# Tables rounded with no mask, a fifth pair of table buffers, and one more table looked up by products

### Which function is being tuned?

```python
e = stack([tbl_f[ids[:, f]] for f in range(26)], axis=1)   # 512 x 26 x 128
combined = concatenate([e, dense[:, None, :]], axis=1)     # 27 slots
z = einsum('bfd,bgd->bfg', combined, combined)[:, triu_i, triu_j]   # 351 pairs
h = relu(concatenate([z, dense], 1) @ W_top1 + b_top1)     # 479 -> 512
h = relu(h @ W_top2 + b_top2)                              # 512 -> 256
y = h @ W_top3                                             # 256 -> 1
```

### What was edited?

The mask and the buffers upper go. ScalarE copies the loaded table itself into table_hi as float32r (`round_table`), and VectorE subtracts table_hi, read as float32, from the table. The ring of table_hi and table_lo gets a fifth pair. Feature 7 (1250 rows) is looked up by products for tiles 2 and 3 (unit 7, 256 columns, all hots by VectorE), and no longer gathered for them. ScalarE makes only chunk 5 of units 0 to 6. Nine warm-up products instead of twelve; loads, hots, copies and turns are reordered. The declarations of upper and of its semaphore are left out below; eight columns of indentation are cut.

```diff
 I16 = mybir.dt.int16
-U32 = mybir.dt.uint32
 F32R = mybir.dt.float32r
-HIGH_BITS = 0xFFFFF000
 ALU = mybir.AluOpType
...
 UNITS = [((1, 8), 0), ((9, 10), 0), ((18, 19), 0), ((20, 22), 0), ((25,), 0),
- ((0,), 1), ((2,), 1)]
+ ((0,), 1), ((2,), 1), ((7,), 2)]
 FRONT = sum(first == 0 for _, first in UNITS)
-CHUNKS = [8, 8, 8, 8, 8, 10, 10]
+CHUNKS = [8, 8, 8, 8, 8, 10, 10, 10]
 LOOKED_UP = [f for fs, _ in UNITS for f in fs]
...
 SLOT_OF = [FEATURES] + LOOKED_UP + [f for f in range(FEATURES) if f not in LOOKED_UP]
-BY_ACT = [[5], [5, 7], [5, 7], [5, 7], [5], [5], [5]]
+BY_ACT = [[5], [5], [5], [5], [5], [5], [5], []]
 BY_DVE = [[c for c in range(n) if c not in cs] for n, cs in zip(CHUNKS, BY_ACT)]
...
 SPLITS = [1, 0] + list(range(2, TABLES))
-RAWS, TABLE_RING, RING_DVE, RING_ACT = 3, 4, 6, 2
-WARM_UP = 12
+RAWS, TABLE_RING, RING_DVE, RING_ACT = 3, 5, 6, 2
+WARM_UP = 9
 HALF = CHUNKS[0] // 2 * DIM
...
 gram = gram_pair[:, 0, :, :]
-pairs = upper[0][0:J * R, 0:S * PLACES].rearrange("p (s q) -> p s q", s=S)
-zt = [upper[1][0:PLACES, S * J * R * b:S * J * R * (b + 1)].rearrange("p (s j r) -> p s j r", s=S, j=J)
+zt_at, pairs_at, h1_at, late_end = [PAIR * SLOTS * R + n for n in (0, 2 * S * J * R, 2 * S * J * R + S * PLACES,
+                                                                  2 * S * J * R + S * PLACES + N1)]
+assert late_end <= raw_end[-1]
+zt = [raws[0:PLACES, zt_at + S * J * R * b:zt_at + S * J * R * (b + 1)].rearrange("p (s j r) -> p s j r", s=S, j=J)
       for b in range(2)]
-h1 = upper[0][:, S * PLACES:S * PLACES + N1].rearrange("p (c m) -> p c m", c=C1)
+pairs = raws[0:J * R, pairs_at:h1_at].rearrange("p (s q) -> p s q", s=S)
+h1 = raws[:, h1_at:late_end].rearrange("p (c m) -> p c m", c=C1)
 h2 = whole.rearrange("p (c t m) -> p c t m", c=C2, t=TILES)
...
     if t == TILES - 1:
-        sizes = [4, 4, 3, 3, 1]
+        sizes = [4, 3, 3, 3, 1]
     else:
...
     load_table(3)
-    sp.dma_start(dense_t[:, :, :, :], dense).then_inc(dense_loaded, 16)
-    for u in range(2, len(UNITS)):
-        load_id_rows(sp, u)
+    load_id_rows(sp, 2)
     load_table(4)
     load_table(5)
+    load_id_rows(sp, 3)
+    load_table(6)
+    load_id_rows(sp, 4)
+    load_table(7)
+    sp.dma_start(dense_t[:, :, :, :], dense).then_inc(dense_loaded, 16)
+    load_table(8)
+    load_id_rows(sp, 5)
+    load_id_rows(sp, 6)
+    load_id_rows(sp, 7)
+    load_table(9)
+    load_table(10)
+    load_table(11)
     sp.dma_start(w1p_sb[:, :, :], w1_pairs).then_inc(weights_loaded, 16)
     sp.dma_start(w1d_sb[:, :], w1_dense).then_inc(weights_loaded, 16)
-    load_table(6)
     sp.dma_start(w2_sb[:, :, :], w2.rearrange("(c p) n -> p c n", p=P)).then_inc(weights_loaded, 16)
...
     sp.dma_start(b2_sb[:, :], b2).then_inc(weights_loaded, 16)
-    for k in range(7, TABLES):
-        load_table(k)
     def turn_grams(t):
...
                 if c == 0 and i == 0 and u >= FRONT:
-                    pe.wait_ge(embedded, sum(moves_of[:FRONT]))
+                    pe.wait_ge(embedded, sum(moves_of[:max(FRONT, u - 1)]))
                 if k == 0 and c < CHUNKS[0] // 2:
...
                 if c == begin:
-                    pe.wait_ge(hi_ready, SPLITS.index(k) + 1)
                     pe.wait_ge(lo_ready, SPLITS.index(k) + 1)
...
     def layer_1_dense(t, n):
-        if n == 0:
-            if t == 0:
-                pe.wait_ge(weights_loaded, 16 * 6)
-                pe.wait_ge(embedded, moved_for(LAST))
-            else:
-                pe.wait_ge(h2_dve, t)
-                pe.wait_ge(h2_act, t)
+        if n == 0 and t == 0:
+            pe.wait_ge(weights_loaded, 16 * 6)
+            pe.wait_ge(embedded, moved_for(LAST))
+        if n % 2 == 0 and t > 0:
+            pe.wait_ge((h2_dve, h2_act)[n // 2], t)
         pe.matmul(bank_m[:, n // 2, (n % 2) * P:(n % 2 + 1) * P], w1d_sb[:, n * P:(n + 1) * P], dense_t[:, t, :, :],
...
     look_up(6, range(CHUNKS[6]))
+    look_up(7, range(CHUNKS[7]))
+    grams(1)
     turn_groups(2, range(0, 2))
-    grams(1)
     layer_1(0, True)
...
     layer_2(1, 1)
-    turn_groups(3, range(1, 2))
     for n in range(C1):
         layer_1_dense(2, n)
-    turn_groups(3, range(2, 3))
+    turn_groups(3, range(1, 3))
     layer_1(2, False)
...
                               row_id[CHUNKS[u]][:, c:c + 1], None, ALU.is_equal).then_inc(hot_dve_ready, 1)
-    def mask_table(k):
-        n, source = SPLITS.index(k), table_rows(k)
-        dve.wait_ge(table_loaded[k] if k > 0 else rest_loaded, 16)
-        if n >= 2:
-            dve.wait_ge(hi_ready, n - 1)
-        dve.tensor_scalar(upper[n % 2].bitcast(U32)[:, 0:source.shape[1]], source.bitcast(U32), HIGH_BITS, None,
-                          ALU.bitwise_and).then_inc(upper_ready, 1)
     def rest_of_table(k, half):
...
         cols = slice(width * half, width * (half + 1))
-        dve.wait_ge(upper_ready, n + 1)
-        if k >= TABLE_RING:
-            dve.wait_ge(hot_dve_used, HOTS[unit_of[k - TABLE_RING] + 1])
-            dve.wait_ge(hot_act_used, ACT_HOTS[unit_of[k - TABLE_RING] + 1])
-        rest = dve.tensor_tensor(table_lo[(k - 1) % TABLE_RING][:, cols], source[:, cols], upper[n % 2][:, cols],
-                                 ALU.subtract)
+        dve.wait_ge(hi_ready, n + 1)
+        rest = dve.tensor_tensor(table_lo[(k - 1) % TABLE_RING][:, cols], source[:, cols],
+                                 table_hi[(k - 1) % TABLE_RING].bitcast(F32)[:, cols], ALU.subtract)
         if half == 1:
             rest.then_inc(lo_ready, 1)
-    def split_table(k):
-        mask_table(k)
-        rest_of_table(k, 0)
-        rest_of_table(k, 1)
     def unit_and_tables(u, a, b):
-        make_hot(u, range(0, 2))
-        mask_table(a)
+        make_hot(u, range(0, 3))
         rest_of_table(a, 0)
-        make_hot(u, range(2, 3))
+        make_hot(u, range(3, 4))
         rest_of_table(a, 1)
-        make_hot(u, range(3, 4))
-        mask_table(b)
+        make_hot(u, range(4, 5))
         rest_of_table(b, 0)
-        make_hot(u, range(4, 5))
+        make_hot(u, range(5, 6))
         rest_of_table(b, 1)
-        make_hot(u, range(5, 6))
+        make_hot(u, range(6, 7))
     def move_h1(t):
...
     dve.memset(xt[:, :, :, SLOTS:], 0.0).then_inc(pads_ready, 1)
-    make_hot(0, range(0, 4))
-    split_table(1)
-    split_table(0)
-    make_hot(0, range(4, 7))
-    split_table(2)
-    split_table(3)
+    make_hot(0, range(0, 5))
+    rest_of_table(1, 0)
+    rest_of_table(1, 1)
+    rest_of_table(0, 0)
+    rest_of_table(0, 1)
+    make_hot(0, range(5, 7))
+    rest_of_table(2, 0)
+    rest_of_table(2, 1)
+    rest_of_table(3, 0)
+    rest_of_table(3, 1)
     unit_and_tables(1, 4, 5)
     unit_and_tables(2, 6, 7)
-    make_hot(3, range(0, 2))
-    mask_table(8)
+    make_hot(3, range(0, 3))
     rest_of_table(8, 0)
-    make_hot(3, range(2, 4))
+    make_hot(3, range(3, 4))
     rest_of_table(8, 1)
-    make_hot(3, range(4, 6))
+    make_hot(3, range(4, 7))
     make_hot(4, range(0, 2))
-    mask_table(9)
     rest_of_table(9, 0)
...
     rest_of_table(9, 1)
-    make_hot(4, range(4, 7))
-    split_table(10)
-    make_hot(5, range(0, 3))
+    make_hot(4, range(4, 6))
+    rest_of_table(10, 0)
+    make_hot(4, range(6, 7))
+    rest_of_table(10, 1)
+    make_hot(5, range(0, 2))
+    rest_of_table(11, 0)
+    rest_of_table(11, 1)
+    make_hot(5, range(2, 3))
     move_groups(dve, copy, xt_dve, 1, range(0, 2))
...
     make_hot(5, range(5, 9))
+    make_hot(6, range(0, 3))
     move_groups(dve, copy, xt_dve, 1, range(2, GROUPS[1]))
-    make_hot(6, range(0, 9))
+    make_hot(6, range(3, 9))
+    make_hot(7, range(0, 10))
+    move_strips(dve, copy, gram_dve, 1, (0, 1))
     move_groups(dve, copy, xt_dve, 2, range(0, 2))
-    move_strips(dve, copy, gram_dve, 1, (0, 1))
     move_h1(0)
...
                        bias=ones[:, 0:1], scale=-1.0).then_inc(hot_act_ready, 1)
-    def copy_upper(k):
-        n, width = SPLITS.index(k), table_rows(k).shape[1]
-        act.wait_ge(upper_ready, n + 1)
+    def round_table(k):
+        n, source = SPLITS.index(k), table_rows(k)
+        act.wait_ge(table_loaded[k] if k > 0 else rest_loaded, 16)
         if k >= TABLE_RING:
...
             act.wait_ge(hot_act_used, ACT_HOTS[unit_of[k - TABLE_RING] + 1])
-        act.copy(table_hi[(k - 1) % TABLE_RING][:, 0:width], upper[n % 2][:, 0:width]).then_inc(hi_ready, 1)
+        act.copy(table_hi[(k - 1) % TABLE_RING][:, 0:source.shape[1]], source).then_inc(hi_ready, 1)
     def move_look_ups(u):
...
     make_hot(0, 5)
-    copy_upper(1)
-    copy_upper(0)
+    round_table(1)
+    round_table(0)
+    round_table(2)
+    round_table(3)
     make_hot(1, 5)
-    copy_upper(2)
-    copy_upper(3)
+    round_table(4)
+    move_groups(act, copy, xt_act, 0, range(0, 1))
+    move_look_ups(0)
+    round_table(5)
+    make_hot(2, 5)
+    move_groups(act, copy, xt_act, 0, range(1, 2))
+    round_table(6)
+    move_groups(act, copy, xt_act, 0, range(2, 3))
+    move_look_ups(1)
```

(34 more changed lines are left out.)

### What does the profiler show before the change?

How to read it: one execution, slowest core, us unless ns; L and a number is a source line. 1 busy time by engine, 2 the same in 40 slices (tenths; PEclk the granted TensorE clock), 3 DMA queues, 4 the chain that set the end, 5 groups by cost and what they waited for, 6 DMA issues and landing times.

```text
span 106.0 us, 2510 instructions
## 1 busy us (share of the span) xinstructions
PE 97.9 (92%) x995; PEld 84.6 (80%) x995; DVE 68.6 (65%) x133; ACT 59.2 (56%) x91; POOL 65.1 (61%) x69
## 2 busy tenths in 40 slices
PE   5999996789979999999996999999899999999892
PEld 5975884468848888889995989999799899958890
DVE  4999999998899699998536626523810323196211
ACT  4467769749999998599644046241704113272021
POOL 2777777877787877787777777777777730000000
DMA  2999999999476511012173412444164210000000
GB/s 48 345 336 386 371 351 381 399 341 367 144 262 170 211 53 48 29 49 56 49 202 94 100 49 56 176 123 119 50 223 109 65 49 0 6 0 0 6 0 1
DMA packets 8537, 15.44 MB, mean 146 GB/s; under 512 B 3821, under 2 KB 4717, under 8 KB 8526
## 3 DMA queue, kind: packets, MB, share of 16 engines
q1 hardware_dynamic: 6398, 10.96, 30.1%
q0 software_dynamic: 1984, 4.07, 13.7%
q10 hardware_dynamic: 144, 0.26, 1.1%
HBM read 13.95 MB, written 1.33 MB: 144 GB/s over the span
## 4 chain that ended last, share of the span: by engine, by line
PE 69%; DVE 19%; issue 5%; DMA 3%; ACT 1%; DVEq 0%
PE bank_a L393 15%; PE bank_m L436 10%; DVE hot_dve L580 9%; PE bank_a L354 7%; PE bank_a L356 7%; PE bank_m L450 6%; PE bank_m L354 5%; PE bank_t L373 5%; PE bank_m L356 5%; DVE table_lo L601 5%; DVE upper L589 4%; PE bank_m L426 4%; DMA id_rows<-in_onehot_ids 3%; PE bank_t L459 2%; PE bank_a L402 1%
## 5 line engine op out<-in xcount | busy, mean ns | idle before, releaser
L309 POOL DMA_INDIRECT x<-in_table,ids_sb x62 | 64.4, 1039 | 20.0 <-issue 18.0
L580 DVE TENSOR_SCALAR hot_dve<-id_rows,row_id 128x1024 fp32r<-128x1024 int16 (+2 forms) x50 | 27.3, 594 | 0.7 <-PE bank_m L356 0.5
L354 PE MATMUL bank_a<-hot_dve,table_hi 128*128 128x512 f32 x46 | 19.1, 416 | 2.7 <-DVE hot_dve L580 2.6
L356 PE MATMUL bank_a<-hot_dve,table_lo 128*128 128x512 f32 x46 | 18.0, 392 | 0.0
L393 PE MATMUL bank_a<-xt 128*64 128x54 f32 x512 | 15.8, 223 | 0.2 <-issue 0.2
L393 PEld LDWEIGHTS bank_a<-xt 128*64 128x64 f32 x512 | 15.3, 138 | 0.8 <-issue 0.6
L601 DVE TENSOR_TENSOR table_lo<-raws,upper 128x512 fp32r<-128x512 f32 (+1 forms) x20 | 13.9, 714 | 2.0 <-PE bank_a L356 1.8
L570 DVE COPY raws<-bank_a 32x216 f32<-32x216 f32 (+2 forms) x20 | 9.3, 464 | 7.5 <-PE bank_a L393 5.5
L354 PEld LDWEIGHTS bank_a<-hot_dve,table_hi 128*128 128x128 f32 x46 | 8.6, 188 | 6.4 <-DVE hot_dve L580 4.4
L740 ACT CAST table_hi<-upper 128x1024 fp32r<-128x1024 f32 (+2 forms) x11 | 11.4, 1053 | 3.3 <-DVE upper L589 3.3
L436 PE MATMUL bank_m<-upper,w1p_sb 128*128 128x128 f32 x96 | 12.4, 276 | 0.5 <-ACT upper L767 0.5
(11 more groups left out here) (53 smaller groups left out, 117.3 us busy)
## 6 DMA issues: line engine op xcount, KB each, us to landing
raws<-in_table SPq DMA_DIRECT2D x8, 512.0 KB, 6.6
raws<-in_table SPq DMA_DIRECT2D x2, 640.0 KB, 4.2
x<-in_table,ids_sb POOLq DMA_INDIRECT x62, 3.0
grams<-raws SPq DMA_DIRECT2D x2, 432.0 KB, 2.6
id_rows<-in_onehot_ids SPq DMA_DIRECT2D x3, 256.0 KB, 8.4
w1p_sb<-in_w_pairs SPq DMA_DIRECT2D x1, 768.0 KB
whole<-in_table SPq DMA_DIRECT2D x2, 256.0 KB, 4.4
w_sb<-in_w SPq DMA_DIRECT2D x1, 512.0 KB
```

Of the source, the lines that this page charges most:

```text
L309: pool.indirect_dma_start(x[t % 2][:, s - min(K_OF[t % 2::2]), :], None, tables[f][:, :], bass.IndirectOffsetOnAxis(ap=ids_sb[:, t, f:f + ...
L354: pe.matmul(to, table_hi[(k - 1) % TABLE_RING][:, cols], hot[:, i * width:(i + 1) * width], start=(c == 0), stop=False)
L356: mm = pe.matmul(to, table_lo[(k - 1) % TABLE_RING][:, cols], hot[:, i * width:(i + 1) * width], start=False, stop=(c == CHUNKS[u] - 1))
L580: dve.tensor_scalar(hot_dve[n % RING_DVE][:, 0:width], id_rows[u][:, :], row_id[CHUNKS[u]][:, c:c + 1], None, ALU.is_equal).then_inc(hot_d ...
```

### How long did it take before?

| | |
|---|---|
| runs, median of 3 | 108.17 us (107.87 to 108.22) |
| the profiled execution | 107.8 us, span 106.0 us |
| PE busy | 97.9 us, 92% |
| PEld / DVE / ACT / POOL busy | 84.6 / 68.6 / 59.2 / 65.1 us |
| VectorE hots, line 580 | 50, 27.3 us |
| VectorE subtractions, line 601 | 20, 13.9 us |
| gathers, line 309 | 62, 64.4 us |

### What did the forecast say?

TensorE bounds, with 69% of the chain, VectorE 19%, nearly all in the first 23 us. Sum: -0.65 - 3.7 + 0.1 + 2.4 - 0.2 - 1.0 - 0.5 + 0.2, say -3.4: 104.8 us from 108.17, range 103.8 to 107.0.

### Faster or slower?

Faster: a run takes 3.5% less time than it did.

The changed kernel took 104.3 us (median of four runs, 104.15 to 104.39) against 108.08 for the kernel before: a ratio of 0.965, 95% interval 0.963 to 0.967. Forecast was 104.8, range 103.8 to 107.0. The profiled execution took 104.28 us, its span 102.5 instead of 106.0.

A forecast was written before the change was run, and what follows sets the result against it.

The forecast's parts named there:

- The front: Up to grams(0): shorter warm-up, -0.65 us, and five TensorE gaps closed by masks out and rounding on ScalarE, -3.7 us.
- The 0.3 put back for small margins: Front: hots ready only 0.2 to 2 us ahead of TensorE, so 0.3 us of the gain was given back.
- rival D: ScalarE's list sets the front; casts from raws at 2.0 us delay units 1 to 3: 108.9 us, chance 0.08.
- rival A: Front: one-hots still come late and 1.4 us of the gain stays away: 106.2 us, chance 0.16.
- The warm-up term: TensorE's start: 12 to 9 warm-up products, -0.65 us, if the pace doubles after 5.3 us of unbroken work.
- Unit 7: Feature 7, tiles 2 and 3: TensorE gains 20 products of 0.12 us, +2.4; two transposes saved, -0.2.
- The 256-wide hots: VectorE makes ten of them, 0.28 us each by slope from wider hots, 2.8 us in all.
- the zt chain of tile 2: After grams(2): zt loads there 8.8 to 9.2 us later, TensorE wants them 8.9 after it: +0.1 us.
- the clock: Rival: a gap near 5.2 us after the shorter warm-up keeps 1.2 GHz for 4 us more: 106.8 us, chance 0.07.
- Rival B: Gathers become the bound: tile 2's last lands at 67.5, wanted at 67.4; slower front gathers give 105.8 us, chance 0.12.
- the gap of 1.0: TensorE's gap before unit 6 goes, since three of its hots now stand before the group copies: -1.0 us.

The follow-up runs named there:

- the kernel with two queues: Changed kernel with three of tile 2's nine zt loads issued by ScalarE's queue instead of SyncE's: 103.42 us, ratio 0.9582.
- the controls: The changed kernel again, unaltered, in the second and third sets: 104.42 us (ratio 0.965 to 0.970) and 104.16 us (0.964 to 0.973).
- the passes put back: Changed kernel with one more VectorE pass over every loaded table, in the shape of the removed mask, rounding still on ScalarE: 109.45 us, ratio 1.015.
- the first kernel without unit 7: Changed kernel with feature 7 gathered for tiles 2 and 3 as before, all else as changed: 103.81 us, ratio 0.9637.
- the second kernel without unit 7: Changed kernel without unit 7, with twelve warm-up products and three of tile 2's zt loads on ScalarE's queue: 104.46 us, ratio 0.9691.

### Why was the prediction right?

**The front.** -4.35 was forecast (-0.65 and -3.7), -4.69 measured in the profile. The schedule worked out from rows of before held nearly everywhere. Rows of VectorE's timeline of the changed kernel,

```profile
12.51 1.29 DVE L594 TENSOR_TENSOR table_lo<-raws,table_hi 128x512 fp32r<-128x512 f32 x2 [0.38 <-ACT table_hi L736]
...
27.00 0.69 DVE L594 TENSOR_TENSOR table_lo<-raws,table_hi 128x512 fp32r<-128x512 f32 x1 [0.28 <-ACT table_hi L736]
...
44.73 1.56 DVE L594 TENSOR_TENSOR table_lo<-raws,table_hi 128x640 fp32r<-128x640 f32 x2 [2.84 <-ACT table_hi L736]
```

start at 12.51 (foretold 12.75), 27.0 (27.0) and 44.73 ("about 45"). Table 5 was the exception: foretold rounded by 18.6, its rounding ran from 18.33 to 19.38 behind a wait of 1.15 for its load, and TensorE's product at 22.08, the first that needs the last hot of unit 1, came 0.15 late. The 0.3 put back for small margins was hardly needed. A cast from raws takes what the cast from upper took, 1.05, so rival D had no ground; and since no look-up product waited longer than that 0.15 for a hot, rival A had none either.

**The warm-up term** is the one that needs a correction: its mechanism holds where the pace doubles late, as in the profiled executions of before (at about 6.7) and after (6.2), but between medians it is about nothing, because an earlier doubling makes VectorE's subtraction of table 1 the next bound, at 9.0 to 9.4.

**Unit 7.** The twenty products run from 55.40 to 57.90, 2.5 us (forecast 2.4), 0.12 apart. The 256-wide hots were put at 0.28; the sixteen narrow hots of line 584 take 5.12 us together, and six of them at 384 columns and 0.34 leave 0.31 for each of the other ten. That unit 7 trades TensorE's time for gathers is seen in the two kernels without it.

**The step that was mis-sized** is the zt chain of tile 2: "+0.1" for TensorE arriving 8.9 us after `grams(2)`, with the loads there after 8.8 to 9.2. TensorE would have arrived after 8.7 (in the kernel with two queues, which has no wait), but the last load landed after 9.6 in the first profile and after 9.3 and 9.2 in the controls; the hole was 0.78, 0.45 and 0.38. I had the store and the nine loads as before, 2.6 and 3.55 us. They took 4.0 and 3.24 in the first profile and 3.6 and 3.25 in the controls, together 7.3, 6.9 and 6.8 instead of 6.2. The 1.6 to 2 us assumed for the landing of the last load, for which no row stood, was nearly right: 1.46 to 1.53. The rivals had named one-hots, gathers, the clock and ScalarE's list as the next loss; it was this chain of transfers.

What the store ran beside differs. The queues of the DMA engines between the issue of the store and that of the first load (packets, MB, share of the engines' time), in the changed kernel, 72.9 to 76.9:

```profile
q1 hardware_dynamic: 144, 0.44, 27.7%
q0 software_dynamic: 100, 0.20, 21.3%
q8 instruction: 1, 0.02, 1.8%
```

and in the kernel before, 76.5 to 78.8:

```profile
q1 hardware_dynamic: 144, 0.44, 54.5%
q0 software_dynamic: 50, 0.13, 17.3%
```

The single packet of the instruction queue has 16 KB and keeps one of the 16 DMA engines for 0.9 to 1.3 us. In the nine profiles in which it starts between 0.2 us before the store's issue and 0.54 after it, the store took 3.3 to 4.0 us. In the other five, the kernel before among them, it starts 2.3 us or more after the issue; there the store took 2.45 to 2.8, and the loads behind it 3.55 to 4.25 instead of about 3.24 (six loads 3.0 instead of 2.26). The two go together in all fourteen profiles; that the packet is the cause is not shown, since no run moved it.

**Rival B.** "There is no slack" was too strict: the gathers came earlier too, and none was waited for. Tile 2's first gather started at 48.32 in the kernel before, and here at

```profile
46.68 0.99 POOL L315 DMA_INDIRECT x<-in_table,ids_sb  x1 [0.30 <-issue]
```

and with the passes put back at

```profile
48.57 0.95 POOL L316 DMA_INDIRECT x<-in_table,ids_sb  x1 [0.30 <-issue]
```

With the change, eleven masks less and some hots more, the same gather came 1.6 us forward (48.32 to 46.68); the passes put back moved it 1.9 back (to 48.57), and the last gather from 80.78 to 83.18. In the eight other profiles of kernels with unit 7 and without passes it starts at 46.4 to 47.4, so at least 0.9 of this is clear of what varies; in the first kernel without unit 7 it starts at 45.33. That is the direction that the Trainium skill (SBUF — State Buffer, "DVE blocks DMA" trap) gives, and here the trace agrees, though GpSimd pays only a part of the 7.7 us that the eleven passes ahead of that gather last. Without this the last group of tile 2 would have waited, by an estimate: its last gather starts at 63.32, and 1.6 us later, with 2.6 to land, it is there at 67.5, while TensorE turns that group from 66.27 on. In the second kernel without unit 7 that group does wait, 1.0 us.

The sum came out 0.15 us from the difference of the two profiles (-3.35 against -3.50) by errors of opposite sign, which is partly luck: the front 0.34 and the second stage 0.25 better than foretold (-4.69 against -4.35, +0.35 against +0.6: 2.4 and 0.1 less the gap of 1.0 and the eight transposes, 0.9), the third, with the wait for zt, 0.39 worse (+0.79 against +0.4) and the last 0.05. The hole and its restart are 0.9 us against 0.1, so the rest of the third stage came some 0.4 better than foretold, which no run divides. The medians differ by 3.8, 0.3 more than the profiles.

### What carries over to other kernels?

When one engine feeds another just in time, walk both lists with durations of the trace against the consumer's steps; the margins tell which of several edits carries the gain, here the removed passes and not the buffers or the warm-up. After a front has been shortened, look first at the store and load chains behind it: they start earlier, but keep or lengthen their own latency. Here nine small loads in one queue took 3.2 us, and two queues brought that to 2.3. Work moved from gathers to products is worth its price only as long as gathers are what the consumer would wait for.

### What was not expected of the hardware?

TensorE's pace doubled at moments between 4.3 and 7.1 us in executions with nine or twelve warm-up products, all of which start at 1.12, and near 10.4 us in one with six and a gap of 1.3.

The store of tile 2's grams, 432 KB, took 2.45 to 4.0 us at the same stage, and whether it was long went with one 16 KB packet of the instruction queue that fell beside it or behind it. The cause is left open: no run was aimed at it.
